# Attention block: approximate scores run one place ahead in the slot, the turn of the row maxima closes the slot, the maxima stay float32

### What is the reference?

```python
# x: 8 x 512 x 128; 16 heads of 64; all float32
xn = layernorm(x)
q, k, v = xn @ w_q, xn @ w_k, xn @ w_v             # per head
a = where(causal, -inf, q @ k.T / 8)               # 512 x 512 per head
y = softmax(a, axis=3) @ v
out = x + y @ w_o + ffn(xn)                        # ffn: 64 tiny relu networks of 16 hidden units
```

### What was edited?

At place c TensorE and VectorE now treat piece c+1 of pair slot+3, and at place 4 piece 0 of pair slot+4. The transpose of the maxima of pair slot+3 comes at the end of TensorE's slot. The maxima stay float32 in a tile padded with zeros to 128 columns, the transpose is a 128 x 128 one in float32, and scaling and rounding to float16 are done in the copy out of PSUM. The opening part computes one more piece (piece 0 of pair 3). Pair and piece of a place come from the new function `approx_at`.

```diff
--- before.py
+++ after.py
@@ -40,6 +40,7 @@
     LIFT = 8.0 * float(np.log(64.0))
     BIG = -1.0e30
     LOWEST = -3.0e38
+    MAXES = CH
     HALF = T // 2
 
 
@@ -83,6 +84,9 @@
     def ffn_at(slot, place):
         spots = [(1, 3), (1, 4)] + [(s, c) for s in range(2, PAIRS) for c in ((2, 3, 4) if s < 4 else (3, 4))]
         return [u for u, spot in enumerate(spots) if spot == (slot, place)]
+
+    def approx_at(slot, place):
+        return (slot + 3, place + 1) if place + 1 < CH else (slot + 4, 0)
 
     PROLOGUE = [("X", 0), ("Q", 0), ("K", 0), ("Q", 1), ("K", 1), ("Q", 2), ("K", 2), ("Q", 3), ("K", 3),
                 ("V", 0), ("V", 1), ("V", 2), ("V", 3), ("Q", 4)]
@@ -201,8 +205,7 @@
         VW = D + 1
         v_hi = sb("v_hi", [P, QUADS, TT, 4, VW], f16)
         v_lo = sb("v_lo", [P, QUADS, TT, 4, D], f16)
-        mx = sb("mx", [P, 2, 2 * TT], f32)
-        mx16 = sb("mx16", [P, 2, 2 * TT], f16)
+        mx = sb("mx", [P, 2, P], f32)
         mrow = sb("mrow", [2 * TT, 2, P], f16)
         p32 = sb("p32", [P, 2, CH * 512], f32)
         p_hi = sb("p_hi", [P, 2, CH * 512], f16)
@@ -224,7 +227,7 @@
 
 
         def turned_to(p):
-            return approx_bank[(CH * p + CH - 1) % 2][0:2 * TT, 0:P // 2].bitcast(f16)
+            return approx_bank[(CH * p + CH - 1) % 2][:, 0:P]
 
         x_in = [sem(f"x_in{n}") for n in range(NB)]
         w_in_qk = sem("w_in_qk")
@@ -244,7 +247,6 @@
         mrow_in = [sem(f"mrow_in{s}") for s in range(SB)]
         approx_done = sem("approx_done")
         max_done = sem("max_done")
-        mx16_done = sem("mx16_done")
         turned = sem("turned")
         mrow_done = sem("mrow_done")
         score_done = sem("score_done")
@@ -387,7 +389,8 @@
 
             pool.memset(v_hi[:, :, :, :, D:VW], 1.0).then_inc(consts, 1)
             pool.memset(wout[:, :, :], 0.0).then_inc(consts, 1)
-            pool.wait_ge(consts, 12)
+            pool.memset(mx[:, :, 2 * TT:P], 0.0).then_inc(consts, 1)
+            pool.wait_ge(consts, 13)
             pool.memset(stack[D:D + 1, :, K_MX, :, :], MSC).then_inc(consts, 1)
 
 
@@ -629,10 +632,6 @@
                                                   mx[:, b, h * TT + i:h * TT + i + 1])
                     at += w
                 last.then_inc(max_done, 1)
-                if c == CH - 1:
-                    dve.wait_ge(max_done, CH * g + CH)
-
-                    V.tensor_scalar(mx16[:, b, :], mx[:, b, :], -1 / MSC, LIFT / MSC, ALU.mult, ALU.add).then_inc(mx16_done, 1)
 
 
             def max_rows(n, p):
@@ -640,7 +639,7 @@
                 dve.wait_ge(turned, g + 1)
                 if positive(g - 1):
                     dve.wait_ge(mrow_in[(p - 2) % SB], 16 * uses(n, p - 2))
-                V.tensor_copy(mrow[:, p % 2, :], turned_to(p)).then_inc(mrow_done, 1)
+                V.tensor_scalar(mrow[:, p % 2, :], turned_to(p)[0:2 * TT, :], -1 / MSC, LIFT / MSC, ALU.mult, ALU.add).then_inc(mrow_done, 1)
 
             def p_low(g, p, c):
                 s = slice(c * 512, (c + 1) * 512)
@@ -676,6 +675,8 @@
                             maxes(p, p, c)
                         if p < 2:
                             max_rows(0, p)
+                        else:
+                            maxes(p + 1, p + 1, 0)
                         if p == 1:
                             variances(*rest, done)
                     if job[:2] == ("V", 0):
@@ -699,8 +700,9 @@
                             y_norm(PAIRS * n + slot - 1, slot - 1, 1)
                         if c == 4:
                             y_norm(PAIRS * n + slot, slot, 0)
-                        if not (last and slot + 3 >= PAIRS):
-                            maxes(PAIRS * n + slot + 3, slot + 3, c)
+                        ahead, part = approx_at(slot, c)
+                        if not (last and ahead >= PAIRS):
+                            maxes(PAIRS * n + ahead, ahead, part)
                         if c - 1 in LOW_DVE and not (last and slot + 1 >= PAIRS):
                             p_low(PAIRS * n + slot + 1, slot + 1, c - 1)
                         for job in table[slot, c]:
@@ -794,8 +796,10 @@
                 last.then_inc(approx_done, 1)
 
             def turn_maxima(g, p):
-                pe.wait_ge(mx16_done, g + 1)
-                nc.tensor.transpose(turned_to(p), mx16[:, p % 2, :], id16[:, :]).then_inc(turned, 1)
+                if g == 0:
+                    pe.wait_ge(consts, 14)
+                pe.wait_ge(max_done, MAXES * (g + 1))
+                nc.tensor.transpose(turned_to(p), mx[:, p % 2, :], id32[:, :]).then_inc(turned, 1)
 
             def scores(n, p, c):
 
@@ -854,7 +858,7 @@
                         pe.wait_ge(w_lo_done, 5)
                     job(0, True, *j, x_read=1 if j[:2] == ("Q", 0) else None)
                     if j[:2] == ("V", 1):
-                        pe.wait_ge(consts, 13)
+                        pe.wait_ge(consts, 14)
                         for c in range(2):
                             scores(0, 0, c)
                     if j[:2] in APPROX_MADE:
@@ -862,6 +866,9 @@
                         for c in range(CH):
                             approx(0, p, c)
                         if p < 2:
+                            turn_maxima(p, p)
+                        else:
+                            approx(0, p + 1, 0)
                             turn_maxima(p, p)
                 for c in range(2, CH):
                     scores(0, 0, c)
@@ -878,11 +885,12 @@
                                 x_read=at["X", 0] + 1 if j[:2] == ("Q", PAIRS) else None,
                                 y_read=at["Y", O_PAIRS[j[1]][-1] - PAIRS * (j[1] < 0)] + 1 if j[0] == "O" else None,
                                 o_read=at["O", -1] + 1 if j[0] == "R" else None)
-                        if not (last and slot + 3 >= PAIRS):
-                            approx(n, slot + 3, c)
-                        if c == 0 and not (last and slot + 2 >= PAIRS):
-                            turn_maxima(PAIRS * n + slot + 2, slot + 2)
+                        ahead, part = approx_at(slot, c)
+                        if not (last and ahead >= PAIRS):
+                            approx(n, ahead, part)
                         pv(n, first, PAIRS * n + slot, slot, c)
+                    if not (last and slot + 3 >= PAIRS):
+                        turn_maxima(PAIRS * n + slot + 3, slot + 3)
 
             def epilogue():
                 for j in numbered_epilogue():
```

### What did one profiled run look like?

One profiled execution on the slowest core, in us unless ns is written; L12 is line 12 of the kernel. 1 busy time (PEld: TensorE's weight loads), 2 busy tenths in 40 slices (PEclk: granted clock), 3 DMA queues, 4 the chain that ended last, 5 costly groups with the idle time before them and its releaser, 6 DMA issues.

```text
span 662.1 us, 21333 instructions
## 1 busy us (share of the span) xinstructions
PE 605.4 (91%) x7312; PEld 418.3 (63%) x7312; DVE 592.7 (90%) x1885; ACT 550.0 (83%) x1043; POOL 458.5 (69%) x521
## 2 busy tenths in 40 slices
PE   2458999999999999999999999999999999999684
PEld 1125676677757776677767776677766676667552
DVE  5887999999989999999999999899999999899832
ACT  3238998889989898889988899789988899789771
POOL 3005697758876697658876598668877598667882
PEclk9679999999999999999999999999999999999998
DMA  9442443244324343344334343434344244433200
GB/s 257 99 95 51 97 98 79 68 98 114 77 71 97 83 113 77 87 96 102 77 83 98 82 102 77 98 81 98 81 98 95 67 101 94 97 73 92 49 1 17
DMA packets 67596, 58.28 MB, mean 88 GB/s; under 512 B 8608, under 2 KB 67104, under 8 KB 67488
## 3 DMA queue, kind: packets, MB, share of 16 engines
q1 hardware_dynamic: 67488, 56.91, 35.9%
HBM read 4.32 MB, written 2.10 MB: 10 GB/s over the span
## 4 chain that ended last, share of the span: by engine, by line
PE 46%; DVE 38%; issue 7%; SPq 3%; POOL 3%; ACT 1%; DMA 0%; DVEq 0%; POOLq 0%; ACTq 0%
PE job L725 15%; PE score L725 12%; DVE approx L628 12%; PE y L725 9%; PE approx L725 5%; DVE qk L598 4%; DVE y L655 4%; DVE mx L628 3%; DVE mx L635 3%; DVE yT L601 3%; DVE p_lo L648 3%; DVE v_lo L594 3%; PE job L760 3%; POOL p_lo L398 1%; SPq L294 1%
## 5 line engine op out<-in xcount | busy, mean ns | idle before, releaser
L398 POOL TENSOR_TENSOR p_lo<-p,p_hi 128x512 f16<-128x512 f32 x256 | 309.2, 1213 | 139.3 <-ACT p_hi L483 139.3
L628 DVE CUSTOM_DVE_ANT_0 approx<-approx,maskb 128x512 f32<-128x512 f32 (+3 forms) x512 | 242.7, 506 | 24.3 <-PE approx L725 22.6
L476 ACT ACTIVATE p<-score 128x512 f32<-128x512 f32 x320 | 192.5, 602 | 56.2 <-PE score L725 50.2
L725 PE MATMUL score<-stack 128*128 128x512 f16 (+7 forms) x1024 | 222.0, 301 | 0.5 <-ACT p L476 0.4
L483 ACT ACTIVATE p_hi<-p 128x512 f16<-128x512 f32 x320 | 204.1, 638 | 1.7
L725 PE MATMUL y<-v_hi,p_hi 128*128 128x65 f16 x1280 | 149.4, 194 | 6.7 <-POOL p_lo L398 4.9
L725 PE MATMUL y<-v_lo,p_hi 128*128 128x64 f16 x1280 | 149.6, 194 | 0.0
L725 PE MATMUL y<-v_hi,p_lo 128*128 128x65 f16 x1280 | 149.5, 193 | 0.0
L725 PEld LDWEIGHTS y<-v_hi,p_hi 128*128 128x128 f16 x1280 | 120.0, 97 | 26.3 <-POOL p_lo L398 6.5
L725 PE MATMUL approx<-stack 128*128 128x512 f16 (+3 forms) x512 | 123.1, 303 | 9.5 <-DMA stack<-qk 6.0
L725 PEld LDWEIGHTS y<-v_lo,p_hi 128*128 128x128 f16 x1280 | 118.5, 98 | 8.0
(11 more groups left out here) (78 smaller groups left out, 959.4 us busy)
## 6 DMA issues: line engine op xcount, KB each, us to landing
stack<-qk SPq DMA_DIRECT2D x384, 128.0 KB, 2.4
xs<-x_dram SPq DMA_DIRECT2D x8, 256.0 KB, 5.6
out_dram<-res SPq DMA_DIRECT2D x8, 256.0 KB, 2.7
stack<-mrow SPq DMA_DIRECT2D x64, 2.0 KB
w_raw<-wqT_dram SPq DMA_DIRECT2D x1, 512.0 KB, 3.8
w_raw<-wkT_dram SPq DMA_DIRECT2D x1, 512.0 KB, 6.0
w_raw<-wvT_dram SPq DMA_DIRECT2D x1, 512.0 KB, 7.0
w_raw<-wo_dram SPq DMA_DIRECT2D x1, 512.0 KB, 8.3
```

The source lines that it names most:

```text
L398: pool.tensor_tensor(p_lo[:, p % 2, s], p32[:, p % 2, s], p_hi[:, p % 2, s], ALU.subtract).then_inc(p_lo_pool, 1)
L476: nc.scalar.activation(p32[:, p % 2, c * 512:(c + 1) * 512], score_bank[(CH * p + c) % 2][:, :], ACT.Exp, scale=SCALE).then_inc(exp_done, 1)
L628: last = V.tensor_tensor_reduce(src[:, at:at + w], src[:, at:at + w], maskb[:, T - w:T], 1.0, LOWEST, ALU.add, ALU.max, mx[:, b, h * TT + ...
L725: return nc.tensor.matmul(o, l, r, start=start, stop=stop)
```

### What were the times without the change?

| | |
|---|---|
| time, median of 3 runs | 663.2 us (662.7 to 664.8) |
| the profiled execution's own time | 663.93 us |
| its span in the trace | 662.1 us |
| TensorE matmul busy | 605.4 us (91%) |
| VectorE busy | 592.7 us (90%) |
| ScalarE busy | 550.0 us (83%) |
| GpSimd busy | 458.5 us (69%) |

### What happened to the run time?

New time over old: 1.032, so slower.

The changed kernel takes 685.15 us (median of 4 runs, 681.7 to 687.77) against 663.63 us before (4 runs, 662.7 to 664.8). The ratio is 1.032, with a 95% interval of 1.027 to 1.037: slower by 3.2%. The profiled execution took 684.5 us, with a span of 682.7 us.

The account below looks back on a forecast made before the run. The prediction saw the kernel alternating between two limits, TensorE (46% of the chain) and VectorE (38%). Of TensorE's idle time, 8 times 1.3 or 10 us, it took about 7 as gain, forecasting 656 us, between 649 and 664.

Parts of the forecast that it names:

- The scaling leaves VectorE and the transpose no longer waits: Scaling, 64 times at least 0.3 us, about 19 us, leaves VectorE; TensorE's 32 waits at the transpose total 14.5 us.
- The padded float32 transpose costs TensorE about the same: At the transpose of the maxima: padded float32 costs TensorE about what the float16 one did.
- About 7 us come of it, at most 10: Over the kernel: most of TensorE's idle time may go, 8 times 1.3 is 10 us; about 7 taken.
- The ceiling: TensorE's idle time, 1.3 us per 75 us, most of which may go: 8 times 1.3 is 10 us.
- The slot of 9.30 us: Slot with VectorE busy 9.20 us and TensorE 8.98; only slots like it have some 0.3 us to give.
- The copy stands behind VectorE's reading of Q, so one coupling gets tighter, for about 3 us off the 10: At place 0, approximate piece 1 needs the bank VectorE copies maxima from, after reading Q; about 7 of 10 us taken.
- the dense ones: Slots where ScalarE fills 8.59 of 8.66 us; nothing is gained there.
- A side forecast: TensorE waits for the copy at place 0 in nearly every slot: 16 us less 7, about 672 us; chance of slower 0.13.

Follow-up runs that it names:

- float32 part alone: Kernel before with float32 maxima in the padded tile, float32 transpose at its old place, scaling in the copy out of PSUM, old piece order: 647.04 us, ratio 0.9736.

### Why was the prediction wrong?

The prediction was 656 us, faster by some 7 us; the changed kernel took 685.15 us, slower by 3.2%. The main cause: the new order makes TensorE wait at place 0 for VectorE's copy of the maxima, and in VectorE's list that copy stands behind the four operations that normalise the next batch (1.69 us in slot 1) and behind the reading of Q (0.54 us in every slot). With the normalising moved behind place 0 the changed kernel took 666.45 us instead of 685.15; with the copy put ahead of both it took 649.51 us. The same move of the normalising in the kernel before changed nothing (ratio 1.0006, 0.9993 to 1.0018). From kernel to kernel: 664.96 us before, less 17.9 for the scaling that is gone from VectorE (the float32 part alone took 647.04), plus 2.5 for the order of the pieces as such, plus 16.9 for the copy behind the reading of Q, plus 18.7 for the normalising ahead of the copy (the falls of the clock behind it included; this last step is uncertain by the 1.3 us by which the kernel before differed between the two measurements), make 685.15. The same steps for one batch in the middle of the kernel are 75.19 us, less 2.47, plus 0.04, plus 2.39, plus 1.66: 76.81 us.

**The scaling leaves VectorE and the transpose no longer waits: right.** VectorE's busy time fell by 23.6 us, and TensorE's wait for the maxima at the transpose from 14.5 to 2.0 us.

**The padded float32 transpose costs TensorE about the same: right.** It adds 0.11 to 0.14 us to the chain, the float16 one 0.15 us, or 0.22 us where it had waited.

**About 7 us come of it, at most 10: wrong, too small.** The float32 part alone gained 17.9 us (647.04 against 664.96 us, ratio 0.9736). The ceiling was TensorE's idle time, 1.3 us in 75. But a matmul's record is longer than what it adds when it follows another closely: 0.38 us against 0.22 for the approximate one. A wait breaks that overlap, and the loss is booked as busy: at one transpose that waited 0.32 us by the profile, 0.48 us were lost. A TensorE "busy 73.7 us of 75" did a batch in 72.72 us when it waited less. The slot of 9.30 us, which was to give 0.3 us at most, gave 0.58. The second error in this term was the size of the scaling: 0.3 us was its median, while its records add up to 34.6 us over 64 (mean 0.54).

**The copy stands behind VectorE's reading of Q, so one coupling gets tighter, for about 3 us off the 10: this is the step that failed.** The coupling was named rightly, but its price was not 3 us: the late copy cost 35.6 us in all, 16.9 by the reading of Q and 18.7 by the normalising, which the prediction did not see ahead of the copy. For the part that it did see, the measured price was 0.3 us in seven slots of eight, the dense ones too, 2.39 us per batch. A side forecast of the prediction had put it at 0.25 us a slot, 16 us, and had come to 672 us; that price was nearly right. But it alone would not have made the kernel slower: with the normalising moved and the copy still behind the reading of Q, the gain of 17.9 us outweighed it and the time was level with before (ratio 1.0025). What made the change a loss is the part that neither forecast had.

**What was missed.** VectorE's list for slot 1 begins with the normalising of the next batch, ahead of the copy. Before the change nothing asked for the copy before place 1, so its 1.4 us (by the records of that kernel) were hidden. The bank decides this: piece 1 of the approximate scores uses the bank of the transposed maxima, and it moved from place 1 to place 0. Seven waits of 1.8 us came, 11.9 us by the length of slot 1 with and without them (seven times 12.15 less 10.45). Part of each was a wait of VectorE in its turn: beside a subtraction on GpSimd the four operations took 1.77 us there and 1.11 us where they were moved to.

**The clock added to it.** 18.7 us went with the normalising moved, more than those waits. In three of the seven slots with the long wait, the granted clock fell behind it to the lower level (at 146 us to means of 0.59 and 0.56 over two us each, after two us in which TensorE had been busy for 0.28); two of these slots took 13.8 and 13.9 us from transpose to transpose where the four others took 12.1, and the first one, a shorter slot, took 11.5 us against 8.2 with the normalising moved, which is again 1.6 us more than the wait explains. That makes some 5 us in all. In the kernel with the normalising moved no such fall was seen between 60 and 620 us, nor in the kernel with the new order and float16 maxima, whose seven waits in slot 1 lasted 1.6 us. This agrees with the Trainium skill, "TensorE: Matmul & The Clock Gate", section "What's actually happening", by which a hardware monitor sets the clock by how busy the array has recently been. Why it fell in three slots and not in the other four is open, and no run held the wait and prevented the fall, so that these 5 us are a reading of the trace; the remaining 2 us or so lie in the start and the end of the kernel and weren't taken apart.

### What carries over to other kernels?

Before work is moved ahead by one step on one engine, list for each wait that moves with it what now stands in front of its release in the other engine's list, once for every slot that differs: an occasional job at the head of a list (here one slot in eight) is free only as long as nobody needs what comes behind it. The buffer that two uses share decides it, so follow the bank and not the data. And take idle time of TensorE as a lower bound of what waits cost: a matmul behind a wait loses its overlap with its neighbours, and that loss is counted as busy or as "issue".

### What did the runs show of the hardware?

The scaling of 128 x 8 elements, SBUF to SBUF on VectorE, took from 0.17 to 0.97 us in the kernel before. One of the long ones, with GpSimd's subtraction beside it (start, us, engine):

```profile
334.77 1.16 POOL L398 TENSOR_TENSOR p_lo<-p,p_hi 128x512 f16<-128x512 f32 x1
...
334.99 0.97 DVE L635 TENSOR_SCALAR mx<-mx 128x8 f16<-128x8 f32 x1
```

It begins 0.22 us into the subtraction and ends within 0.03 us of its end (335.96 and 335.93 us). All 64 follow one pattern. The 45 that took over 0.2 us began while an instruction of GpSimd was running, and each ended 0.02 to 0.03 us behind the end of that instruction. The 19 short ones, 0.17 us each, began while GpSimd was idle or in the last 0.04 us of its instruction; one at 299.26 us began 0.02 us before a subtraction ended (298.12 plus 1.16 us is 299.28). A subtraction that began during a short one did not lengthen it. The four normalising operations behave alike: in the changed kernel, with a subtraction running when they began, they took 1.77 us; moved to where GpSimd was idle, 1.11 us:

```profile
298.83 1.15 POOL L401 TENSOR_TENSOR p_lo<-p,p_hi 128x512 f16<-128x512 f32 x1 [0.59 <-ACT p_hi L486]
...
299.06 1.77 DVE L584 TENSOR_SCALAR xn<-xs,rstd,shift 128x128 f32<-128x128 f32 x4
...
214.40 1.16 POOL L401 TENSOR_TENSOR p_lo<-p,p_hi 128x512 f16<-128x512 f32 x1 [0.59 <-ACT p_hi L486]
...
216.08 1.11 DVE L584 TENSOR_SCALAR xn<-xs,rstd,shift 128x128 f32<-128x128 f32 x4
...
217.68 1.16 POOL L401 TENSOR_TENSOR p_lo<-p,p_hi 128x512 f16<-128x512 f32 x1 [2.12 <-ACT p_hi L486]
```

This fits the Trainium skill, "GPSIMD Engine Reference", section "Specifications", which lists the SBUF interfaces as shared with VectorE, with contention for instructions in a 2-port perf mode; in which mode these operations ran, no row shows. The scaling in the copy out of PSUM, on the other hand, took 0.268 to 0.279 us in all 64 instances of the changed kernel:

```profile
L642 DVE TENSOR_SCALAR mrow<-approx x64: 268/269/279, 30.9 to 644.2; 8x128 f16<-8x128 f32 x64
```

Of the 2.47 us per batch that the float32 part gained, 2.11 lie in the four of the eight intervals from transpose to transpose whose scaling took 0.65 to 0.97 us. So most of that gain came, by the rows, from a scaling that GpSimd could stretch over fivefold; no run here stopped GpSimd to show it alone.
